# A row of y staged in PSUM for its low part, two banks for dense units, and other ends of the layers

### What is the reference?

```
def _gcn_conv(x, W, b, src, dst, norm, n_nodes):   # norm = dinv[src] * dinv[dst]
    xw = x @ W
    msg = xw[src] * norm[:, None]
    out = jax.ops.segment_sum(msg, dst, num_segments=n_nodes)
    return out + b
...
h = _gcn_conv(x, W1, b1, src, dst, norm, n)
h = _gcn_conv(h, W2, b2, src, dst, norm, n)
h = _gcn_conv(h, W3, b3, src, dst, norm, n)
return layernorm(x + h)
```

### Which lines change?

- For most tiles ScalarE, after the high part, also copies the y row to PSUM (bank 4 in the second and third layer, the bank of the windows in the first), and VectorE's subtraction reads the row there. New semaphores order these copies; in the first layer `build_window` waits for the low parts that use its bank.
- Bank 4 no longer takes units: two banks, not three.
- In the first layer the two tiles of a pair are split in two successive quads, not in one.
- The last group of a layer puts each of its chunks into a window (32 columns) of its own, so it has 128 slot rows, not 64; the constants for that are set at the start.
- At the end of each layer the last quad's sum comes ahead of the placement of the group before it (second and third layer), and in the first layer the products of the last three tiles are put elsewhere among the sums and placements.

```diff
-    SPLIT0_QUAD = [UNITS0_FROM - 2 if b < 2 else LOAD0_QUAD[b] + 1 for b in range(PAIRS0)]
+    SPLIT0_QUAD = [UNITS0_FROM - 2 if k < 2 * PAIR else LOAD0_QUAD[k // PAIR] + 1 + k % PAIR for k in range(TILES)]
...
+    def staged(layer, k):
+        return len(splits_at(layer, SPLIT_QUAD[layer][k])) == 1 and SPLIT_QUAD[layer][k] >= 0
...
+    def staged0(k):
+        return k >= 2 * PAIR and len(splits0_at(SPLIT0_QUAD[k])) == 1
...
-    LAST_ROWS = -(-LAST_CHUNKS // CPW) * WIDE
+    LAST_AT = group_chunk(GROUPS - 1)
+    LAST_ROWS = LAST_CHUNKS * WIDE
...
-        UNIT_BANKS = (3, 6, 4)
+        UNIT_BANKS, STAGE_BANK = (3, 6), 4
...
@@ TensorE, sum_quad
-                for k, c in enumerate(chunks_of(n)):
+                for k in range(len(chunks_of(n))):
                     if closes_layer(n):
                         pe.wait_ge(last_gathered[k], 16 * (layer + 1))
-                    window, turn = divmod(c - group_chunk(own_of(g)), CPW)
-                    at = window * WIDE
+                    at = k * WIDE
                     mm = pe.matmul(ps[at:at + WIDE, g % BANKS, :], wide_hot[:, r, k, :], ring[:, RING_ORDER[r] * CPQ + k, :],
-                                   start=(turn == 0), stop=(turn == CPW - 1 or c + 1 == USED), tile_position=(0, at), skip_group_check=True)
+                                   start=opens, stop=closes, tile_position=(0, at), skip_group_check=True)
...
@@ TensorE, build_window
+                if w >= EARLY_WINDOWS and splits > 0:
+                    pe.wait_ge(split0_ready, splits)
...
@@ TensorE, dense_layer
-                    last = q == DENSE_QUADS - 1
-                    if last:
-                        place_group(g - 1)
                     sum_quad(QUAD_AT[layer] + q)
-                    if a == 0 and q > 0 and not last:
+                    if a == 0 and q > 0:
                         place_group(g - 1)
...
@@ TensorE, first_layer
-                    if late:
-                        for t in finished_at(0, q):
-                            multiply_tile(TURN_OF[0][t], TURN_BANK)
                     if q == LAYER_QUADS[0] - 1:
                         place_group(g - 1)
+                        multiply_part(TURN_BANK, turned_sb, range(FB // 2, FB))
+                        sum_quad(q)
                         turn_done_tile(TILES - 2)
-                        sum_quad(q)
                         continue
                     sum_quad(q)
+                    if late:
+                        pe.wait_ge(turn_copied, TILES - 2)
+                        pe.wait_ge(h_ready, TILES - 3)
+                        multiply_part(TURN_BANK, turned_sb, range(0, FB // 2))
...
@@ TensorE, last_tile of the first layer
+                place_group(GROUP_AT[1] - 1)
                 pe.wait_ge(turn_copied, TILES - 1)
                 multiply_part(TURN_BANK, turned_sb, range(0, FB // 2))
-                place_group(GROUP_AT[1] - 1)
-                multiply_part(TURN_BANK, turned_sb, range(FB // 2, FB))
...
                 mm.then_inc(tile_turned, 1)
+                multiply_part(TURN_BANK, turned_sb, range(FB // 2, FB))
...
@@ ScalarE, high_part
-                act.copy(y_parts[n % YSLOTS][:, 0, :],
-                         y_rows[n % YSLOTS][:, 1, :] if tile in LOADED[layer] else tile_of(source(tile))).then_inc(high_ready, 1)
+                rows = y_rows[n % YSLOTS][:, 1, :] if tile in LOADED[layer] else tile_of(source(tile))
+                act.copy(y_parts[n % YSLOTS][:, 0, :], rows).then_inc(high_ready, 1)
+                if staged(layer, tile):
+                    act.wait_ge(split_ready, n)
+                    act.copy(ps[:, STAGE_BANK, :], rows).then_inc(y_staged, 1)
...
@@ ScalarE, high0
+                if staged0(k):
+                    q = SPLIT0_QUAD[k]
+                    act.wait_ge(split0_ready, k)
+                    act.wait_ge(win_kept, sum(window_quad(w) < q for w in range(WINDOWS)) + len(windows_at(q)[:1]))
+                    act.copy(ps[:, BUILD_BANK, :], rows).then_inc(y0_staged, 1)
...
@@ VectorE, low_part (low0 likewise, from BUILD_BANK)
-                dve.tensor_tensor(y_parts[n % YSLOTS][:, 1, :], y_rows[n % YSLOTS][:, 1, :] if tile in LOADED[layer] else tile_of(source(tile)),
+                rows = y_rows[n % YSLOTS][:, 1, :] if tile in LOADED[layer] else tile_of(source(tile))
+                if staged(layer, tile):
+                    dve.wait_ge(y_staged, staged_before(layer, tile) + 1)
+                    rows = ps[:, STAGE_BANK, :]
+                dve.tensor_tensor(y_parts[n % YSLOTS][:, 1, :], rows,
                                   y_parts[n % YSLOTS][:, 0, :].bitcast(F32), ALU.subtract).then_inc(split_ready, 1)
...
@@ VectorE, dense_layer
-                    if not last:
-                        finish_quad(n)
+                    finish_quad(n)
                     if a == 0 and q > 0:
                         add_group(g - 1, units_before(layer, 0) + units, residuals)
+                    last = q == DENSE_QUADS - 1
+                    if last:
+                        split_slots(g)
```

More of the change, by code:

```diff
@@ L204, in splits0_at @@
     def splits0_at(q):
-        return [k for k in range(TILES) if SPLIT0_QUAD[k // PAIR] == q]
+        return [k for k in range(TILES) if SPLIT0_QUAD[k] == q]
     def units_at(layer, q):
@@ L211, in splits_at, with staged_before, splits0_by @@
         return [k for k in range(TILES) if SPLIT_QUAD[layer][k] == q]
+    def staged(layer, k):
+        return len(splits_at(layer, SPLIT_QUAD[layer][k])) == 1 and SPLIT_QUAD[layer][k] >= 0
+    def staged_before(layer, tile):
+        return sum(staged(m, k) for m in range(1, layer + 1) for k in range(TILES) if m < layer or k < tile)
+    def staged0(k):
+        return k >= 2 * PAIR and len(splits0_at(SPLIT0_QUAD[k])) == 1
+    def splits0_by(q):
+        return sum(at <= q for at in SPLIT0_QUAD)
     def first_quad(layer, own):
@@ L251, in resident0 @@
     def resident0(k):
-        return source0(k) >= EARLY_DENSE and SPLIT0_QUAD[k // PAIR] < touch_quad(0, source0(k))
+        return source0(k) >= EARLY_DENSE and SPLIT0_QUAD[k] < touch_quad(0, source0(k))
     def residual_split(t):
@@ L299, in gcn_three_layers_resnorm @@
     LAST_CHUNKS = USED - group_chunk(GROUPS - 1)
-    LAST_ROWS = -(-LAST_CHUNKS // CPW) * WIDE
+    LAST_AT = group_chunk(GROUPS - 1)
+    LAST_ROWS = LAST_CHUNKS * WIDE
+    LAST_BASES = slice(WINDOWS_USED - CPQ, WINDOWS_USED)
     assert 0 < LAST_CHUNKS <= CPQ <= CHUNKS - group_chunk(GROUPS - 1)
@@ L314, in gcn_three_layers_resnorm @@
     assert all(LAST_GROUP[t] + 1 < GROUPS for t in range(LOOP_TILES[LAYERS - 1])) and window_quad(WINDOWS - 1) < LAYER_QUADS[0] - 1
+    assert FINISH[0][-1] == (LAYER_QUADS[0] - 2, 0, TILES - 3) and TURN_OF[0][TILES - 3] == TILES - 3
     assert all(q < LAYER_QUADS[layer] for layer in range(LAYERS) for q, late, t in FINISH[layer])
@@ L317, in gcn_three_layers_resnorm @@
     assert all(len(windows_at(q)) <= WIDE0_SLOTS for q in UNIT0_QUAD) and REST_AT + 2 < UNITS0_FROM and (TILES - 1) % PAIR == 0
-    assert all(SPLIT0_QUAD[b] < UNIT0_QUAD[b * EARLY_DENSE] for b in range(PAIRS0))
+    assert all(SPLIT0_QUAD[k] < UNIT0_QUAD[k // PAIR * EARLY_DENSE] for k in range(TILES))
+    assert all(len(units0_at(SPLIT0_QUAD[k])) in (1, 2, 3) for k in range(TILES) if staged0(k))
     assert 0 < EARLY_GROUPS and group_chunk(EARLY_GROUPS + BOUNDARY) >= EARLY_DENSE * (EDGES // N + 1) + BOUNDARY * CPW
@@ L652, in gcn_three_layers_resnorm @@
         high_ready = sem("high_ready")
+        y_staged = sem("y_staged")
         split_ready = sem("split_ready")
@@ L664, in gcn_three_layers_resnorm @@
         high0_ready = sem("high0_ready")
+        y0_staged = sem("y0_staged")
         split0_ready = sem("split0_ready")
@@ L1224, in turn_lines @@
                 pe.wait_ge(low_ready, 1)
-                pe.matmul(ps[:, GROUP_BANK, 0:WINDOWS_USED], ones[0:1, :], lo_f[0:1, OFFSET:CHUNKS:CPW],
+                pe.matmul(ps[:, GROUP_BANK, 0:WINDOWS_USED], ones[0:1, :], lo_f[0:1, OFFSET:CHUNKS:CPW], start=True, stop=True)
+                pe.matmul(ps[:, GROUP_BANK, LAST_BASES], ones[0:1, :], lo_f[0:1, LAST_AT:LAST_AT + CPQ],
                           start=True, stop=True).then_inc(low_spread, 1)
                 for k in range(CPQ):
-                    mm = pe.matmul(ps[k * WIDE:(k + 1) * WIDE, IOTA_BANK, SLOT_AT:SLOT_AT + GROUPS], ones[0:1, 0:WIDE],
-                                   lo_f[0:1, OFFSET + k * CPW:CHUNKS:CPG], start=True, stop=True, tile_position=(0, k * WIDE))
+                    slots = ps[k * WIDE:(k + 1) * WIDE, IOTA_BANK, SLOT_AT:SLOT_AT + GROUPS]
+                    pe.matmul(slots, ones[0:1, 0:WIDE], lo_f[0:1, OFFSET + k * CPW:CHUNKS:CPG], start=True, stop=True, tile_position=(0, k * WIDE))
+                    mm = pe.matmul(slots[:, GROUPS - 1:GROUPS], ones[0:1, 0:WIDE], lo_f[0:1, LAST_AT + k:LAST_AT + k + 1],
+                                   start=True, stop=True, tile_position=(0, k * WIDE))
```

(63 more changed lines are left out.)

### What does the profiler show before the change?

How to read it: one execution, slowest core, us unless ns; L and a number is a source line. 1 busy time by engine, 2 the same in 40 slices (tenths; PEclk the granted TensorE clock), 3 DMA queues, 4 the chain that set the end, 5 groups by cost and what they waited for, 6 DMA issues and landing times.

```text
span 2257.2 us, 32933 instructions
## 1 busy us (share of the span) xinstructions
PE 1997.5 (88%) x10202; PEld 1144.5 (51%) x10202; DVE 1483.6 (66%) x3673; ACT 799.1 (35%) x1502; POOL 1602.3 (71%) x1680
## 2 busy tenths in 40 slices
PE   6664778989989987779999999999799999999986
PEld 6321223445444432236666666666366666666652
DVE  8636775777777764445555555556667777777777
ACT  0502553444444433223333333334333333333321
POOL 1177777777777777747777777777577777777775
PEclk7777898999999999999999999999899999999997
DMA  8666887888788888757888888888788888998886
GB/s 292 226 199 198 266 278 225 247 253 241 240 279 274 283 257 251 241 181 243 252 246 245 251 266 265 274 279 286 249 255 268 274 269 268 294 302 287 289 278 225
DMA packets 286714, 580.98 MB, mean 257 GB/s; under 512 B 72915, under 2 KB 132240, under 8 KB 286544
## 3 DMA queue, kind: packets, MB, share of 16 engines
q0 software_dynamic: 131344, 429.32, 61.4%
q1 hardware_dynamic: 155200, 149.59, 20.1%
HBM read 511.68 MB, written 67.06 MB: 256 GB/s over the span
## 4 chain that ended last, share of the span: by engine, by line
PE 28%; POOL 24%; issue 9%; DVE 2%; DMA 1%; ACT 0%; DVEq 0%; POOLq 0%; ACTq 0%
POOL ring L1025 24%; PE ps L1363 19%; PE ps L1250 6%; PE ps L1292 1%; DMA ring<-y_dram,kept 1%; PE ps L1261 1%; PE ps L1262 1%; DVE acc L2237 0%; PE ps L1418 0%; DVE acc L2025 0%; PE ps L1320 0%; DVE ring L2187 0%; DVE onehot L2186 0%; DVE h_sb L2034 0%; PE ps L1276 0%
## 5 line engine op out<-in xcount | busy, mean ns | idle before, releaser
L1025 POOL DMA_INDIRECT ring<-y_dram,kept x1632 | 1573.4, 964 | 536.4 <-issue 490.0
L1250 PE MATMUL ps<-ring,onehot 128*32 128x512 f32 x3264 | 460.5, 630 | 75.7 <-DMA ring<-y_dram,kept 74.8
L2237 DVE SCALAR_TENSOR_TENSOR acc<-ps,acc 128x512 f32<-128x512 f32 x494 | 341.2, 691 | 265.0 <-PE ps L1363 239.2
L1363 PE MATMUL ps<-dense_first,wide_a 128*128 128x512 f32 x1144 | 318.4, 400 | 12.6 <-DVE dense_first L2206 5.3
L1623 ACT CAST wide_a<-onehot 128x512 fp32r<-128x512 uint8 (+1 forms) x297 | 173.7, 594 | 305.1 <-PE ps L1363 199.4
L1363 PEld LDWEIGHTS ps<-dense_first,wide_a 128*128 128x128 f32 x1144 | 212.5, 190 | 100.9 <-issue 19.0
L1363 PE MATMUL ps<-dense_next,wide_a 128*128 128x512 f32 x820 | 237.0, 398 | 0.0
L1990 DVE TENSOR_TENSOR onehot<-ps,kept 128x128 f32<-128x128 f32 x408 | 117.0, 288 | 149.5 <-PE ps L1250 147.3
L1363 PE MATMUL ps<-dense_first,y_rows 128*128 128x512 f32 x756 | 210.2, 399 | 2.0 <-DVE dense_next L2206 1.2
L1584 ACT CAST ring<-ps 128x490 uint8<-128x490 f32 x228 | 154.5, 694 | 118.3 <-PE ps L1320 117.3
L2025 DVE SCALAR_TENSOR_TENSOR acc<-ps,mask,acc 128x512 f32 x276 | 193.2, 741 | 2.7 <-PE ps L1262 1.8
(11 more groups left out here) (289 smaller groups left out, 2280.7 us busy)
## 6 DMA issues: line engine op xcount, KB each, us to landing
onehot<-a_dram SPq DMA_DIRECT2D x456, 64.0 KB
ring<-y_dram,kept POOLq DMA_INDIRECT x1632, 4.3
y_dram<-acc SPq DMA_DIRECT2D x99, 256.0 KB, 12.0
a_dram<-ring SPq DMA_DIRECT2D x19, 784.0 KB, 5.7
acc<-in_x_dram SPq DMA_DIRECT2D x1, 12288.0 KB
y_dram<-acc SPq DMA_DIRECT2D x12, 1024.0 KB, 7.9
out_dram<-acc SPq DMA_DIRECT2D x48, 256.0 KB
w_sb<-in_x_dram SPq DMA_DIRECT2D x24, 256.0 KB
```

The lines of the kernel that those rows point to most:

```text
L1025: pool.indirect_dma_start(ring[:, s, :], None, y_dram[layer], bass.IndirectOffsetOnAxis(ap=rows, axis=0)).then_inc(done, 16)
L1250: mm = pe.matmul(ps[at:at + WIDE, g % BANKS, :], wide_hot[:, r, k, :], ring[:, RING_ORDER[r] * CPQ + k, :], start=(turn == 0), stop=(turn ...
L1363: mm = pe.matmul(ps[:, bank, :], wide_slots[n % WIDE_SLOTS][:, P * k:P * (k + 1)], y_parts[(TILES * (layer - 1) + tile) % YSLOTS][:, part, :],
L2237: dve.scalar_tensor_tensor(out=rows, in0=ps[:, UNIT_BANKS[n % len(UNIT_BANKS)], :], scalar=0.5, in1=rows, op0=ALU.mult, op1=ALU.add).then_ ...
```

### What were the times without the change?

| what | value |
|---|---|
| time, median of 3 runs | 2265.96 us (2264.84 to 2267.3) |
| the profiled execution: its time, its span | 2259.02 us, 2257.2 us |
| PE busy | 1997.5 us (88%), 10202 matmuls |
| DVE busy | 1483.6 us (66%) |
| ACT busy | 799.1 us (35%) |
| POOL busy | 1602.3 us (71%), of it 1573.4 us in 1632 gathers, mean 964 ns |
| chain that ended last, by engine | PE 28%, POOL 24%, issue 9%, DVE 2%, DMA 1% |
| the same, by line | gather L1025 24%, units L1363 19%, sums L1250 6%, tile products L1292 1% |
| VectorE's low parts (L2206, L2212) | 680 to 688 ns each |

### What happened to the run time?

New time over old: 1.0051, so slower.

The changed kernel takes 2275.19 us, median of 10 runs (2271.67 to 2279.73); the kernel before, in 10 runs, 2264.18 us (2260.76 to 2267.3). The ratio is 1.0051, 95% interval 1.0039 to 1.0063: slower by some 11 to 12 us. The profiled execution took 2273.96 us with a span of 2272.1 us, against 2259.02 and 2257.2 us.

The account below looks back on a forecast made before the run. GpSimd's back-to-back gathers were taken to bound the program until its last third, TensorE the third layer's middle. Ends -9, gathers -5 and banks +10 gave 2262 us, range 2249 to 2276.

Parts of the forecast that it names:

- the strongest way to the slow side: Third layer: the bank wait strikes in every group, 31 times 0.9 us, which with the same gains makes 2280 us.
- added copies should be free: ScalarE, 35% busy, makes the row copies to PSUM at no cost in time.
- The banks: With two banks, third-layer units wait for additions: about 0.9 us of TensorE, some 11 times; about 10 us more, none hidden.
- The third layer's middle is bound by TensorE: There TensorE's quads of gathered rows and dense units follow without a gap, with one gather in hand at most.
- The gathers: Gathers meeting a subtraction shorten with its operand in PSUM: 2.5 us in the second layer, 3 in the first, 5 less.
- The ends: Last group's sum in four column groups: 3 to 4 us less in each first two layers, third 2 to 3; about 9.

### Why was the prediction wrong?

The forecast was 2262 us, a little under the kernel before; the measured 2275.19 us lie 11 to 12 us above it. That they are still inside the range, up to 2276, is luck: the strongest way to the slow side that the forecast named was more waits of the units for their banks (31 of them, 2280 us), and not the wait that came.

The main cause of the measured outcome is two new waits of TensorE, each worth some 12 us by the ratios. One: in the first layer the next window (of the dense matrix, built by TensorE in PSUM) waits for the low part of a y row, because the row's copy uses the window's bank; the waits lie where the rows come from DRAM; with the first layer's copies left out, and all else as in the changed kernel, it took 2261.55 us, 0.9995 of the kernel before and not 1.0051. Two: in the third layer two banks make a unit wait for VectorE's addition; the kernel before with two banks and nothing else took 2272.39 us, 1.0054 of its time. The gains, from the ends, the pairs and the shorter gathers, are real and smaller than the two together; with no copies and three banks the kernel took 2250.39 us, 0.996.

Point by point:

- **ScalarE's "added copies should be free", as ScalarE was 35% busy. This is the step that failed.** ScalarE's time was indeed free: with the loaded rows' high part made twice in place of the copy, the stretch lost 3.3 us and not 18.2. What cost was the bank. The copy goes where the windows are built, so TensorE's next window waits for high part, copy and subtraction in turn, and where the row is late also for its load: 1.92 us at 640 us, with the load ahead of it, and 3.50 us at 778.88, with gathers idle up to 5.82 us behind. The prediction counted the copy by its engine's load and did not follow the new wait in `build_window`, which the diff shows. The term, left at zero, measures 18.2 us between gathers 384 and 504 (of 1632) in the profile, and 12.7 us by the ratios of the whole kernel with and without the first layer's copies, where the gathers' gain there is given back too.
- **The banks, 10 us more, "none of it is hidden".** Held in size: two banks alone cost 12.2 us by the ratio (8.9 by the medians) and 10.1 us in the profile's gathers 1344 to 1584; in the changed kernel the same stretch lost 13.4 us. The mechanism is the one forecast, with waits such as 0.82 us for an estimated 0.9; in the third layer there were 18, 13.9 us in all, and not some 11. A part of them was hidden, as the next point has it.
- **"The third layer's middle is bound by TensorE".** Only half so. The chain of waits ran through TensorE there, but in the whole of the kernel before no gather waited over 0.3 us for a sum. GpSimd and TensorE ran at the same pace, each nearly full (between gathers 1344 and 1584 TensorE was busy for 302.8 of 306.8 us). In the changed kernel waits of TensorE early in the third layer (4.8 us from 1693 to 1875 us, gathers 1200 to 1344) did not delay the gathers, and those after gather 1344 did: up to gather 1584 the gathers stood idle for 18.2 us over the usual gap of 0.30 us each. That the ring's slots covered the first ones is argued, not shown.
- **The gathers, 5 us less.** Held in size: with the subtraction reading SBUF, and all else as in the changed kernel, it took 2280.23 us, 5.0 us more by the medians and 7.9 by the ratios. The sum of the gathers was 20 us shorter than before, but 4.3 us of this lie between gathers 1344 and 1584, where the gathers waited for TensorE and it did not count. In the first layer about 2.8 us up to gather 384 came from the pairs of tiles split over two quads (in the kernel with no copies and three banks they are all that differs there), a part of the change that the prediction did not price.
- **The ends, 9 us less.** The term was too large. In the changed kernel the first layer's end gave 3.5 us, as forecast, the second's 0 to 1 us, and the third's 0.8 us, no more than single executions differ there (with two banks and the old ends it took 0.7 us longer than before); in the kernel with nothing but the ends and the pairs they gave 5.9 us. The forecast took the sum's shorter time as the gain and did not ask what then comes last. The sum now stands ahead of the older group's placement, and it waits for the last gathers to land; the older placement then comes behind it. The second layer's end in the timeline of the changed kernel, and the third's in its chain:

```profile
1611.88 5.33 PE L1270 MATMUL ps<-ring,onehot 128*32 128x512 f32 x16 [2.20 <-DMA ring<-y_dram,kept]
...
1617.14 0.50 PE L1281 MATMUL ps<-place_rows 128*128 128x512 f32 x1
...
1620.28 0.77 PE L1281 MATMUL ps<-place_rows 128*128 128x512 f32 x1 [2.40 <-DVE place_rows L2038]
```

```profile
2254.03 5.21 DMA ring<-y_dram,kept
2259.29 1.06 PE ps L1270 x2
```

The older group's placement at 1617.14 comes behind the last quad's sum, the last group's 3.14 us later, at 1620.28. In the kernel before, the older placement stood ahead of the last quad's sum and was over when that sum began:

```profile
1608.98 0.77 PE L1261 MATMUL ps<-place_rows 128*128 128x512 f32 x1 [1.47 <-issue]
1609.54 0.63 PE L1262 MATMUL ps<-place_rows 128*128 128x512 f32 x1
1610.10 3.69 PE L1250 MATMUL ps<-ring,onehot 128*32 128x512 f32 x8
```

The changed kernel's chain in the third layer shows the landing, 5.21 us, then the last 1.06 us of the sum: its four chunks no longer add up on the chain, but two placements and their additions now follow each other behind it.

In sum, by the start of each gather less its start in the kernel before, one profile of each: -0.9 us at the start, -5.3 to gather 384, +18.2 to 504, -3.6 to 672, -3.3 to 1140, -2.6 to 1344, +13.4 to 1584, -1.0 to the end, which makes the +14.9 us of the spans. Without the +18.2 this sum would be -3.3. The run comes near to that but shows no clear direction: with the first layer's copies left out the ratio was 0.9995, between 0.998 and 1.0009.

What stays open: with the rows from DRAM kept out of the windows' bank, gather 504 came 14.5 us earlier than in the changed kernel, but the span was only 7.0 us shorter and the time 6 us by the ratios. Some 2.0 us went at the first layer's end, where TensorE waited 4.09 us for gathered rows and then took 3.78 us, at a granted clock of 0.51, for a product of 4 matmuls that took 1.98 us at 1.00 in the changed kernel. For the rest no run shows a cause.

### What carries over to other kernels?

A copy that an idle engine makes for free still takes a place: ask whose bank or buffer it uses, and follow the new wait back to its slowest source, here a load from DRAM, and on to the engine that then stands still. Before a buffer is taken from a rotation (three banks to two), look in the timeline for the place where the consumer is latest, here a group, a norm and a residual in one quad, and compare it with the start of the unit that would want the buffer. When the last step of a stage is shortened or moved forward, check what its order now puts behind the last arrival.

### What did the runs show of the hardware?

A subtraction with both operands in SBUF can lengthen a gather that starts while it runs: of the gathers of the kernel before that start during one, 39 of 58 took over 1.05 us, and of those during which one begins, 1 of 93. In the changed kernel 79 gathers start during a subtraction with one operand in PSUM, and none took over 1.05 us. Two examples follow. In the kernel before, a subtraction ran from 1337.14 us for 0.68 us, and the gather that started at 1337.21 took 1.43 us:

```profile
1337.14 0.68 DVE L2206 TENSOR_TENSOR dense_first<-ring,dense_first 128x512 fp32r<-128x512 f32 x1
...
1337.21 1.43 POOL L1025 DMA_INDIRECT ring<-y_dram,kept  x1 [0.30 <-issue]
```

In the changed kernel, with one operand in PSUM, the timeline has:

```profile
1344.62 0.68 DVE L2241 TENSOR_TENSOR dense_first<-ps,dense_first 128x512 fp32r<-128x512 f32 x1
...
1345.09 0.94 POOL L1043 DMA_INDIRECT ring<-y_dram,kept  x1 [0.30 <-issue]
```

The subtraction takes the same 0.68 us from either place. A gather already under way was not lengthened: in the kernel before one started at 761.41 us, two subtractions ran from 761.90 us on, and it took 0.94 us, while the next, at 762.66 us, took 1.36 us. The Trainium skill, in "SBUF — State Buffer", section "Who interferes with whom", says that a DVE instruction with two SBUF inputs contends with a GpSimd instruction that reads SBUF, through the shared read interface; these rows agree with it, as the gather reads its row numbers from SBUF (`kept`), 1.43 us against 0.94 us with one operand in PSUM.

Some short stops of TensorE were followed by slower work. After the 1.92 us at 640 us the product of 8 matmuls took 5.30 us, where one took 3.60 us in the kernel before, and the granted clock from 640.1 to 644.0 us was 0.56 of the full 2.4 GHz. The sum at 781.62 us, behind the 3.50 us at 778.88, took 1.94 us and not the 1.06 us of the sum at 769.63, at a granted clock of 0.50, which is the lower of TensorE's two levels, 1.2 GHz. Other stops were not: in the kernel before TensorE stood still for 1.84 us ahead of 761.59 us, and the granted clock from 761.5 to 764.0 us was 1.00. Over the stretch from 618.6 to 788.7 us the granted clock was 0.95, against 0.99 in the stretch with the same gathers of the kernel before. It was 0.96 there in the kernel without the first layer's copies, which lost only 1.4 us, so how much of the 18.2 us is the clock's is not shown.
